# A decoder layer on eight cores: transfers, scaling, bias products and wait order changed, and the last attention job's softmax turned by halves

## The edit

The five vectors come in one transfer with the first x; the bias rows come in one transfer of 12 rows on ScalarE's queue, and the masks on SyncE's queue behind `wo_a`. The rms weight is multiplied into `wb[:, 0:2]` by ScalarE in two operations, before by GpSimd in one. A bias product now multiplies all 128 rows by a 0/1 selector (`group_row`), before three rows by ones. Where an instruction has several waits, their order is turned. The order of work of every engine changes in places. Job (1, 1) turns its maxima, makes scores and subtracts by halves. `centre_a` takes its mean from the first of two statistics.

```diff
-            load(x_in[0][:, :], x[0], x_ld[0])
+            load(first_in[:, :], x0_in, x_ld[0])
...
-            sp.wait_ge(rowfill_ok, 1)
-            for h_ in range(PARTS):
-                load(rowt[h_:P:32, :], rows_in, rows_ld)
...
+            load(mask_u8[:, :], mask_in, mask_ld)
...
-            act.dma_start(vecs[:, :], vecs_in).then_inc(vec_ld, 16)
-            act.dma_start(mask_u8[:, :], mask_in).then_inc(mask_ld, 16)
+            act.wait_ge(rowfill_ok, 1)
+            act.dma_start(rowt[0:ROWS, :], rows_in).then_inc(rows_ld, 16)
...
             def norm_x(b):
+                act.wait_ge(rs_ok[b], OF_X)
                 act.wait_ge(xn_ok[b], 1)
-                act.wait_ge(rs_ok[b], OF_X)
...
+            def scale_weights():
+                act.wait_ge(wqg_ld, 16)
+                act.wait_ge(nwf_ok, 1)
+                for k in range(KC):
+                    ac.activation(wb[:, 0:2, k, :], wb[:, 0:2, k, :], ACT.Copy, scale=nwf[:, k:k + 1]).then_inc(scaled_ok, 1)
...
+            def turned_maxima_half(n, b, j):
+                act.wait_ge(mt_mm[b], n + 1 + j)
+                g = slice(64 * j, 64 * j + 64)
+                ac.activation(nmt[b][g, :], turned(b)[g, :], ACT.Copy).then_inc(mt_sb[b], 1)
...
             centre_x(0)
             norm_x(0)
+            normed_a(0)
             centre_x(1)
...
+            weights(0, 0, 1)
             weights(0, 0, 0)
-            weights(0, 0, 1)
+            scale_weights()
+            keys_b(0)
             values_b(0)
+            values_a(1)
             turned_maxima(0, 1)
-            keys_b(0)
...
             weights(1, 0, 1)
+            turned_maxima_half(1, 1, 0)
+            turned_maxima_half(1, 1, 1)
             gate_b(0)
+            weights(1, 1, 0)
             norm_a(0)
-            turned_maxima(1, 1)
-            weights(1, 1, 0)
             weights(1, 1, 1)
+            centre_b(0)
             gate_b(1)
-            norm_a(1)
-            centre_b(0)
             norm_b(0)
             turned_x2(0)
+            norm_a(1)
...
             maxima(0, 0, 1)
             maxima(0, 0, 0)
+            masks()
             queries_a(1, 0)
-            masks()
...
-            def bias_row(dst, row, cols):
-                g = slice(32 * row, 32 * row + PARTS)
-                mm(dst, ones_bf[g, :], high(rowv[g, :])[:, cols], start=True, stop=False, skip_group_check=True)
+            def bias_row(dst, group, cols, start=True):
+                mm(dst, group_row[:, group, :], high(rowv[:, :])[:, cols], start=start, stop=False, skip_group_check=True)
...
+            def turn_maxima_half(n, b, j):
+                pe.wait_ge(nm_ok[b][j], n + 1)
+                nc.tensor.transpose(turned(b)[64 * j:64 * j + 64, :], nm[b][:, 2 * j:2 * j + 2, :].rearrange("p r h -> p (r h)"),
+                                    identb[:, :]).then_inc(mt_mm[b], 1)
+
+            def scores_half(b, j):
+                for c in range(KC):
+                    for r in (2 * j, 2 * j + 1):
+                        g = slice(32 * r, 32 * r + 32)
+                        mm(S[:, r, c, :, :], k_b[b][g, c, :], q_b[b][g, c, :, :], start=(c == 0), stop=False,
+                           skip_group_check=True)
+
+            def subtract_half(n, b, j):
+                pe.wait_ge(mt_sb[b], n + 1 + j)
+                for hd in range(HP):
+                    for r in (2 * j, 2 * j + 1):
+                        g = slice(32 * r, 32 * r + 32)
+                        last = mm(S[:, r, hd // 2, hd % 2, :], head_row[g, hd, :], nmt[b][g, :], start=False, stop=True,
+                                  skip_group_check=True)
+                last.then_inc(s_mm[b][j], 1)
...
-            keep_clock(bank(3), 9)
+            keep_clock(bank(3), 11)
             turn_x(0)
             first_mask()
-            keep_clock(GA[1], 1)
-            turn_x(1)
             query_a(0, 0)
             key_a(0)
             query_a(0, 1)
+            turn_x(1)
+            value_a(0, 0)
+            first_maxima()
...
             attend(1, 0, 1)
-            gate_b(1, 0)
-            gate_b(0, 1)
-            turn_maxima(1, 1)
-            scores(1, 1)
-            subtract(1, 1)
+            turn_maxima_half(1, 1, 0)
+            scores_half(1, 0)
+            subtract_half(1, 1, 0)
+            turn_maxima_half(1, 1, 1)
+            scores_half(1, 1)
+            subtract_half(1, 1, 1)
             out_b(0)
             attend(1, 1, 0)
             attend(1, 1, 1)
+            gate_b(1, 0)
             gate_b(1, 1)
```

More of the change, by code:

```diff
@@ L36 @@
 PARTS = 3
+GROUPS = 4
+ROWS = PARTS * GROUPS
 ROW = D + BD + NE
@@ L67, in decoder_layer @@
         head_of = sb("head_of", [P, HP])
+        group_of = sb("group_of", [P, GROUPS])
+        part_of = sb("part_of", [P, PARTS])
         below = sb("below", [P, 1])
+        group_row = sb("group_row", [P, GROUPS, P], BF16)
         parity = sb("parity", [P, 2])
-        vecs = sb("vecs", [P, 5 * KC])
+        first_in = sb("first_in", [P, D + 5 * KC])
+        vecs = first_in[:, D:]
         mask_u8 = sb("mask_u8", [P, NB * P + NB], U8)
@@ L89, in decoder_layer @@
         mask_row = sb("mask_row", [P, NB, P], BF16)
-        x_in, xc, xn = (each(n, [P, D]) for n in ("x_in", "xc", "xn"))
+        x_in = [first_in[:, 0:D], sb("x_in1", [P, D])[:, :]]
+        xc, xn = (each(n, [P, D]) for n in ("xc", "xn"))
         c_t = sb("c_t", [P, NB, KC, P])
@@ L121, in decoder_layer @@
         GA, GB = ([G[:, b, i, :] for b in range(NB)] for i in range(2))
-        (vec_ld, mask_ld, rows_ld, kv_ld, wk_ld, wv_ld, woa_ld, wqg_ld, wob_ld, wdn_ld, wup_ld) = (
-            sem(n) for n in "vec_ld mask_ld rows_ld kv_ld wk_ld wv_ld woa_ld wqg_ld wob_ld wdn_ld wup_ld".split())
+        (mask_ld, rows_ld, kv_ld, wk_ld, wv_ld, woa_ld, wqg_ld, wob_ld, wdn_ld, wup_ld) = (
+            sem(n) for n in "mask_ld rows_ld kv_ld wk_ld wv_ld woa_ld wqg_ld wob_ld wdn_ld wup_ld".split())
         x_ld, wq_ld, ones_ok = sems("x_ld wq_ld ones_ok")
@@ L127, in decoder_layer @@
         (warm_ok, rowfill_ok, fill_ok, ident_ok, gneg_ok, pattern_ok, mask_ok, keys_ok, nwf_ok, scaled_ok, head_ok, head_row_ok,
-         part_ok) = (sem(n) for n in "warm_ok rowfill_ok fill_ok ident_ok gneg_ok pattern_ok mask_ok keys_ok nwf_ok scaled_ok "
-                     "head_ok head_row_ok part_ok".split())
+         group_row_ok, part_ok) = (sem(n) for n in "warm_ok rowfill_ok fill_ok ident_ok gneg_ok pattern_ok mask_ok keys_ok nwf_ok scaled_ok "
+                     "head_ok head_row_ok group_row_ok part_ok".split())
         (max_mm, nm_ok, s_mm, e_ok) = half_sems("max_mm nm_ok s_mm e_ok")
@@ L189, in rstd, with select_earlier, norm_a @@
                 gp.tensor_tensor(rs[b][:, :], mv[b][:, 1:2], neg_half[:, :], ALU.pow).then_inc(rs_ok[b], 1)
+            def select_earlier():
+                gp.affine_select(out=earlier_query[:, :], in_=earlier_query[:, :], compare_op=ALU.is_ge, fill=BIG,
+                                 base=-OFF, pattern=[[1, EXT]], channel_multiplier=-1).then_inc(pattern_ok, 1)
+            def norm_a(b):
+                rstd(b, mv_r, rs_r, OF_R)
+                rstd(b, mv_a, rs_a, OF_A)
             def ones_beside(b):
@@ L213, in _ @@
             rstd(0, mv_x, rs_x, OF_X)
-            rstd(1, mv_x, rs_x, OF_X)
-            gp.affine_select(out=earlier_query[:, :], in_=earlier_query[:, :], compare_op=ALU.is_ge, fill=BIG,
-                             base=-OFF, pattern=[[1, EXT]], channel_multiplier=-1).then_inc(pattern_ok, 1)
             ones_beside(0)
             ones_beside(1)
[L219 to L226, removed]
+            select_earlier()
+            rstd(1, mv_x, rs_x, OF_X)
+            norm_a(0)
+            norm_a(1)
+            rstd(0, mv_b, rs_b, OF_B)
+            rstd(1, mv_b, rs_b, OF_B)
+            rstd(0, mv_c, rs_c, OF_C)
+            rstd(1, mv_c, rs_c, OF_C)
         @block.scalar
@@ L261, in spread_heads, with spread_groups @@
                               ACT.Copy).then_inc(head_row_ok, 1)
+            def spread_groups():
+                act.wait_ge(head_ok, 2)
+                ac.activation(group_row[:, :, :], group_of[:, :].unsqueeze(2).to_broadcast([P, GROUPS, P]),
+                              ACT.Copy).then_inc(group_row_ok, 1)
+            def scale_weights():
[3 more added lines that the diff above has]
+                    ac.activation(wb[:, 0:2, k, :], wb[:, 0:2, k, :], ACT.Copy, scale=nwf[:, k:k + 1]).then_inc(scaled_ok, 1)
             def keys_a(b):
@@ L286, in residual_a @@
                 act.wait_ge(vb_sb[b], 1)
-                ac.activation(GA[b][:, HALF:HALF + D], x_in[b][:, :], ACT.Copy).then_inc(vb_sb[b], 1)
+                ac.activation(GA[b][:, HALF:HALF + D], x_in[b], ACT.Copy).then_inc(vb_sb[b], 1)
             def turned_maxima(n, b):
@@ L299, in centre_a @@
             def centre_a(b):
-                act.wait_ge(mv_ok[b], OF_A)
-                below_mean(yc[b], GA[b][:, HALF:HALF + D], mv_a[b][:, 0:1]).then_inc(ya_ok[b], 1)
```

(147 more changed lines are left out.)

39 lines of the change are left out of this document (13 added, 26 removed).

## The computation

```python
# x, ctx: (16, 128, 256); 16 heads of 16; eps as in the calls
x = layernorm(x + attn(x))       # own layernorm, causal self attention, biases on Q, K, V, output
x = layernorm(x + xattn(x, ctx)) # rmsnorm(x)*norm_w; q, k, v; masked keys; out @ wo.T; times sigmoid(xn @ wg.T)
x = layernorm(x + ffn(x))        # router softmax over 8 experts, top 2; gelu(down)*combine, up; and a shared expert
```

## Where the time went without the edit

| what | value |
|---|---|
| three timed runs, median (lowest to highest) | 68.69 us (68.14 to 73.55) |
| the profiled execution's own time | 68.35 us |
| span in it, slowest core | 66.5 us |
| granted clock, mean by core | 0.985 to 1.000 |
| TensorE busy by the page (span 65.8 us) | 55.4 us, 84% |
| VectorE | 36.7 us, 56% |
| ScalarE | 32.3 us, 49% |
| GpSimd | 10.9 us, 17% |
| chain that ended last, by engine | TensorE 61%, VectorE 12%, ScalarE 12%, issue 5%, transfers 4% |

### Profiler output for the unedited kernel

One profiled execution on the slowest core, in us unless ns is written; L12 is line 12 of the kernel. 1 busy time (PEld: TensorE's weight loads), 2 busy tenths in 40 slices (PEclk: granted clock), 3 DMA queues, 4 the chain that ended last, 5 costly groups with the idle time before them and its releaser, 6 DMA issues.

```text
span 65.8 us, 1563 instructions; the slowest of 8 cores (64.2 to 66.5 us)
## 1 busy us (share of the span) xinstructions
PE 55.4 (84%) x593; PEld 36.7 (56%) x593; DVE 36.7 (56%) x118; ACT 32.3 (49%) x69; POOL 10.9 (17%) x27
## 2 busy tenths in 40 slices
PE   3997997999499999995869999799599899999400
PEld 1323992979265766673537666544466376788100
DVE  4472778567879803877901498468458317400700
ACT  0939642217400988306158605655693834651460
POOL 5749000006400006000060000003003000000320
PEclk9999999999999999999999999999999999999995
DMA  0726489999940000000000000000000000000022
GB/s 0 192 92 229 44 294 324 264 303 329 316 163 12 10 0 0 0 0 10 0 0 0 0 0 0 10 0 0 5 0 0 0 0 0 0 0 0 0 80 80
DMA packets 2478, 4.54 MB, mean 69 GB/s; under 512 B 540, under 2 KB 1320, under 8 KB 2472
## 3 DMA queue, kind: packets, MB, share of 16 engines
q1 hardware_dynamic: 2184, 4.42, 21.7%
q10 hardware_dynamic: 288, 0.04, 0.4%
HBM read 4.19 MB, written 0.26 MB: 68 GB/s over the span
## 4 chain that ended last, share of the span: by engine, by line
PE 61%; DVE 12%; ACT 12%; issue 5%; DMA 4%; POOL 2%; DVEq 1%; ACTq 0%; POOLq 0%
PE G L636 8%; PE G L795 6%; DMA x_in<-in_x 4%; PE G L907 4%; DVE nm L477 4%; PE G L838 4%; PE G L832 3%; PE S L767 3%; PE G L874 3%; ACT e L295 3%; PE G L686 3%; DVE mask_row L560 3%; PE S L736 3%; PE G L675 3%; PE S L874 3%
## 5 line engine op out<-in xcount | busy, mean ns | idle before, releaser
L477 DVE TENSOR_REDUCE nm<-S 128x8 bf16<-128x1024 f32 x8 | 9.5, 1220 | 2.8 <-PE S L736 2.8
L649 PE MATMUL S<-ones_bf 128*128 128x512 bf16 x16 | 5.9, 521 | 1.1 <-DVE ones_bf L563 1.1
L295 ACT ACTIVATE e<-S 128x1024 f32<-128x1024 f32 x4 | 3.9, 1020 | 1.8 <-PE S L778 1.8
L295 ACT ACTIVATE e<-S,key_bias 128x1024 f32<-128x1024 f32 x4 | 4.2, 1110 | 0.5 <-PE S L778 0.5
L649 PEld LDWEIGHTS S<-ones_bf 128*128 128x128 bf16 x16 | 1.9, 123 | 3.6 <-issue 1.9
L907 PE MATMUL G<-wup,h_t 128*128 128x256 f32 x16 | 3.8, 379 | 0.0
L189 POOL TENSOR_TENSOR rs_b<-mv_b,neg_half 128x1 f32<-128x1 f32 x2 | 1.1, 548 | 15.5 <-DVE mv_b L443 15.5
L189 POOL TENSOR_TENSOR rs_r<-mv_r,neg_half 128x1 f32<-128x1 f32 x2 | 1.1, 548 | 14.7 <-DVE mv_a L496 14.7
L482 DVE STREAM_TRANSPOSE ut<-G 128x512 f32<-128x512 f32 x4 | 2.8, 701 | 1.0 <-PE G L795 1.0
L198 POOL TENSOR_TENSOR wb<-wb,nwf 128x1024 f32<-128x1024 f32 x1 | 1.9, 1894 | 8.6 <-DMA wb<-in_wb 8.6
L500 DVE TENSOR_TENSOR q_b<-G,parity 128x256 f32<-128x256 f32 x4 | 1.7, 415 | 2.9 <-PE G L832 2.9
(11 more groups left out here) (158 smaller groups left out, 129.1 us busy)
## 6 DMA issues: line engine op xcount, KB each, us to landing
wb<-in_wb SPq DMA_DIRECT2D x2, 512.0 KB, 7.8
wup<-in_wup SPq DMA_DIRECT2D x1, 640.0 KB, 12.1
wdn<-in_wdn SPq DMA_DIRECT2D x1, 584.0 KB, 11.3
x_in<-in_x SPq DMA_DIRECT2D x2, 128.0 KB, 2.7
wq<-in_wq SPq DMA_DIRECT2D x2, 128.0 KB, 4.1
wk<-in_wk SPq DMA_DIRECT2D x1, 256.0 KB, 4.6
wv<-in_wv SPq DMA_DIRECT2D x1, 256.0 KB, 5.5
c_t<-in_ctx SPq DMA_DIRECT2D x1, 256.0 KB, 5.9
```

The source lines that it names most:

```text
L295: ac.activation(e[b][:, 2 * j:2 * j + 2, :, :, :].rearrange("p r c a q -> p (r c a q)"), S[:, 2 * j:2 * j + 2, :, :, :].rearrange("p r c a ...
L477: v.tensor_reduce(nm[b][:, 2 * j:2 * j + 2, 0:HP], S[:, 2 * j:2 * j + 2, :, :, :].rearrange("p r c a k -> p r (c a) k"), op=ALU.max, axis= ...
L649: mm(dst.rearrange("p (n k) -> p n k", k=P), ones_bf[:, :], ones_bf[:, :].unsqueeze(1).to_broadcast([P, 4, P]), start=True, stop=True)
```

## Timing with the edit

New time over old: 0.956, so faster.

The kernel after took 65.22 us, median of four runs (65.10 to 65.51); the kernel before took 68.41 us in the same session. The ratio is 0.956, 95% interval 0.948 to 0.964. One of the four runs of the kernel before was a slow one (73.55 us) and is left out of the ratio, by which the gain is 3.0 us.

A forecast was written before the change was run, and what follows sets the result against it. TensorE was taken to bound the middle and set the end; front 0.8, scaling 0.4, waits 0.6 and last job 0.5 sum to 2.3 us from about 68.6, so 66.3 us, range 64.9 to 67.9.

The forecast's parts named there:

- the bias products: Products adding a bias row, made over 12 rows in the prediction's wording: counted as 0.
- the 0.5 us of the turn of x2: Last job's end: the second sequence's normalisation (0.50 us) leaves the chain ahead of the turn of x2, 0.5 us gained.
- the 0.6 us of waits: TensorE starts behind two waits cost 0.14 us, behind one 0.04; some eight on the chain give 0.6 us.
- The last job by halves: Last job: exponentials can start 0.5 us earlier, but a 0.50 us normalisation between halves leaves the second ending as before.
- The front: Before the first query product: one warming product dropped, the second sequence's turn put behind, 0.8 us gained.
- The scaling: Weight scaling moved from GpSimd to ScalarE ends a VectorE stall; about 0.5 us reaches TensorE, counted as 0.4 us.
- the new transfers: The changed transfers: counted as 0.

## Looking back

### Why the time fell by about 3 us, and why the prediction was right in its range and wrong in several steps

**The main cause is the bias products, which the prediction counted as 0.** That step failed. The kernel makes ten products that add a bias row, six of them in the feed-forward part. Each took its operands from 3 of 128 partitions, in the feed-forward part between products over all 128. With these products alone changed to 128 rows the kernel before fell from 68.9 to 66.75 us, ratio 0.971 (0.962 to 0.980), which is 2.0 us; with these products alone changed back to 12 rows the kernel after rose from a ratio of 0.956 to 0.981, which is 1.7 us. The whole gain, by its ratio, is 3.0 us. Put back, the six products of the feed-forward part cost 1.33 us together and the four others 0.4 us. The cost was not in the product's own work but at its edges, as the chain of the kernel before shows on its slowest core (start us, us to the next start, what):

```profile
50.54 0.21 PE S L641
50.75 0.63 PE S L874 x2
51.38 0.45 PE G L874 x2
```

L641 is the bias product over 3 rows, the first L874 is the product right behind it, and the second L874 is a like product behind that one. Over 128 rows the same first pair took 0.11 and 0.43 us. So the product behind a few-row product started 0.10 us later, and the one behind that another 0.20 us later. This could be read ahead: two equal groups of L874 stood beside each other, 0.63 us behind a bias product and 0.45 us behind another L874.

The timelines show where the 0.3 us go. PEld is the weight load of a product. Here is a bias product and the product behind it, first over 3 rows (kernel before, core 1), then over 128 (kernel after, core 2), both 48 to 60 us:

```profile
50.47 0.09 PEld L641 LDWEIGHTS S<-rowv,ones_bf 3*128 3x128 bf16 x1 [0.33 <-issue]
50.47 0.28 PE L641 MATMUL S<-rowv,ones_bf 3*128 3x256 bf16 x1
50.68 0.30 PEld L874 LDWEIGHTS S<-wdn,t 128*128 128x128 f32 x2
50.68 0.70 PE L874 MATMUL S<-wdn,t 128*128 128x256 f32 x2
...
52.62 0.10 PEld L663 LDWEIGHTS S<-rowv,group_row 128*128 128x128 bf16 x1
52.83 0.28 PE L663 MATMUL S<-rowv,group_row 128*128 128x256 bf16 x1
52.83 0.30 PEld L912 LDWEIGHTS S<-wdn,t 128*128 128x128 f32 x2
52.95 0.59 PE L912 MATMUL S<-wdn,t 128*128 128x256 f32 x2
53.38 0.60 PE L940 MATMUL G<-wup,h_t 73*128 73x256 f32 x2
```

The bias product is recorded at 0.28 us in both. Over 128 rows its weights are loaded 0.21 us ahead of it, and the weights of the next product while it runs, 0.12 us ahead of that product. Over 3 rows neither load stands ahead of its product: the first comes after 0.33 us without a load, the second 0.21 us behind the start of the bias product. The last row is a product over 73 rows in the same surroundings (L940), which took 0.43 us to the next start like one over 128 rows. So it is not partial rows as such: 3 and 12 rows paid, 73 did not, and what lies between no run shows. The Trainium skill, "TensorEngine Tiling (Array Packing)", section "Key Properties", says that changing the tiling mode, not just the tile, drains TensorE; by that rule, if a product over so few rows counts as another mode, the array empties on each side of it, and the trace agrees with 0.3 us for the pair. No run here separates a drain from weight loads that could not be made ahead.

**What else was changed brought 0.1 us behind the second turn of maxima.** From that turn to the end of the last normalisation, all eight cores of a kernel agree within 0.1 us, so small sums can be read there. The kernel before took 42.26 us, with its bias products alone widened 40.84, and the kernel after 40.75. The forecast had the 0.5 us of the turn of x2 and most of the 0.6 us of waits in this stretch.

**The last job by halves: foreseen, near zero.** The prediction said that the second half of the exponentials would end as before, since a normalisation of 0.50 us was put between the halves. From the third job's turn of maxima to the last exponential's end the kernel before took 7.71 + 3.70 = 11.41 us and the kernel after 11.39 us; that the third and fourth turn lie closer and the rest longer is only the earlier turn of the first half. With the job made whole again the kernel after took 65.75 us at a ratio of 0.956, the same as with the halves. The halves alone ended this stretch 0.26 us earlier and the way to the turn of x2 was 0.07 us shorter, and the feed-forward stage then took 12.69 us in place of 12.46, which gave 0.23 us of it back: 0.10 us in all.

**The turn of x2 half a microsecond earlier: it came, and was worth nothing at the end.** The normalisation of the second sequence left the chain and the stretch from the last exponential to the turn of x2 fell from 3.22 to 2.67 us, by 0.55, as forecast (0.5). But with the order of work of the kernel before and 128-row bias products, the next stage took 12.39 us, with the new order 12.69 us. From the third job's turn to the end of the work the kernel before with 128-row bias products took 29.9 us, and the kernel after with the old order of waits also 29.9 us. What these two differ in there is in the main the order of work, the halves among it, so that order brings nothing. The forecast took a hand-off reached earlier for an end reached earlier.

**The waits: over-sized.** The prediction counted some eight starts on the chain that would each become 0.1 us shorter, 0.6 us in all. The chain of the kernel before holds five starts of 0.12 to 0.14 us on TensorE, four of them behind the second turn of maxima. With the order of waits put back the kernel took 66.18 us, ratio 0.965 (0.955 to 0.974), too wide to size it; in the trace the stretch from the second turn of maxima to the end of the work grew by 0.21 us. A start of 0.14 us on TensorE became 0.04 though it still stands behind two waits: the order of the two counts, with the one that is met last put first, and not their number, as the prediction had it. Behind the last statistics the new order of waits costs 0.12 us (2.90 us before, 3.02 after, 2.90 with the old order). There ScalarE's last two normalisations now wait first for the root and then for the centred values, which come last. In the chain of the kernel after, core 2, 0.08 us stand between the end of the centring and the normalisation (L240), with an entry of ScalarE's sequencer (ACTq); in the chain of the kernel before it is 0.02 us without that entry:

```profile
59.48 0.02 issue
59.51 0.02 ACTq L385
59.52 0.04 issue
59.57 0.51 ACT o_out L240
```

**The front: the size was right, but not as a gain of every core.** The prediction counted 0.8 us for dropping one warming product and turning the second sequence later. With both put back the kernel took 66.23 us, ratio 0.969 (0.962 to 0.975) against 0.956: 0.8 us. The trace shows less in the middle, 0.43 us of the median core, and more on slow cores: the stretch took 2.3 us on three of eight. What was left out is that two more warming products stand ahead of all: the first turn of x starts at 5.72 us by the median core and not at 5.16, which takes 0.56 us back. So the first query product starts at 6.86 us by the median core and had started at 6.70; on the slowest core it starts at 6.91 and had started at 7.95 us.

**The scaling: the stall is real, the reason for its end was wrong.** GpSimd's operation of 1.89 us held up VectorE on five of eight cores of the kernel before. Here are one core with the stall and one without, from their timelines, 12 to 22 us (core 2, then core 6):

```profile
15.34 1.89 POOL L198 TENSOR_TENSOR wb<-wb,nwf 128x1024 f32<-128x1024 f32 x1 [8.61 <-DMA wb<-in_wb]
15.34 2.17 DVE L560 TENSOR_SCALAR mask_row<-mask_u,any_valid 128x128 bf16<-128x128 uint8 x2
...
14.74 0.48 DVE L560 TENSOR_SCALAR mask_row<-mask_u,any_valid 128x128 bf16<-128x128 uint8 x2
15.03 1.93 POOL L198 TENSOR_TENSOR wb<-wb,nwf 128x1024 f32<-128x1024 f32 x1 [8.05 <-DMA wb<-in_wb]
15.78 0.48 DVE L462 SCALAR_TENSOR_TENSOR q_a<-G,vecs,parity 128x256 f32<-128x256 f32 x1 [0.57 <-PE G L666]
```

A pair that takes 0.48 us alone took 2.17 us beside it, on another core an operation on 128x2 values took 1.39 us in place of 0.16, and a VectorE operation that reads PSUM beside it took its usual 0.48. The stage between the first two turns of maxima took 7.13 to 7.19 us on the three cores without the stall and 7.38 to 8.17 us on those with it; in the kernel after it took 7.43 to 7.49 on all. The stall is not the only thing that moves this stage: in the kernel before with 128-row bias products it took 7.96 us on a core without the stall and 7.07 on the one core that had it. The prediction credited 0.4 us to the move of the scaling to ScalarE. With the scaling put back on GpSimd the small operation still took 0.16 us, because the mask work now begins before the weights land; the time was 65.89 us, ratio 0.963 (0.955 to 0.971), not told apart from the kernel after. So 0.4 us is neither shown nor refuted. The Trainium skill, "GPSIMD Engine Reference", section "Specifications", says that GpSimd shares its SBUF interfaces with VectorE and names VectorE instructions in a 2-port perf mode or with two SBUF inputs; the trace agrees for the 1.39 us operation, which has two, and shows 2.17 us for one with a tensor and a per-partition scalar, of which no run here shows the mode.

**The sum.** The forecast had 1.2 us ahead of the second turn of maxima (0.8 front, 0.4 scaling), 1.1 us mostly behind it (0.6 waits, 0.5 at x2) and 0 for the bias products, 2.3 us. Measured are 3.0 us: 1.7 to 2.0 us for the bias products, 0.1 us for all else behind that turn, and so 0.9 to 1.2 us for all else ahead of it. That last part is a gain of the slow cores. The median core reached the turn at 20.30 us with only the bias products of the kernel before widened, and at 20.27 us in the kernel after; the slowest core at 21.67 and 20.29 us, each in one execution. Late transfers, the stall and the second sequence's turn ahead of the first query may each have held a core back there, and no run shares that part out: the new transfers, which the prediction counted as 0 too, were never put back alone, nor the earlier place of the mask work. The time fell inside the range partly by luck, as a cost of 1.7 to 2.0 us that was left out and about 1.0 us counted too much behind that turn met.

### What to carry to other kernels

A tiny product over a few partitions between full ones is paid at both its edges: compare the same product behind it and elsewhere, and if they differ, widen the small one with zeros. An early start of one stage is a gain only if the next stage's own waits move with it, so compare stage lengths as well as starting times. Where an instruction has two waits, put the one that is met last first, and look on each engine which that is. Where the slowest of eight cores is timed, an occasional stall counts more than its median says.

### What the runs showed of the hardware that was not expected

- A bias product over 12 rows and the product behind it took 0.21 + 0.63 us, over 128 rows 0.11 + 0.43 us, with the same count of columns. A product over 73 rows took 0.43 us to the next start, like one over 128.
- The order of two waits ahead of one TensorE instruction changes its start by 0.10 us (0.14 against 0.04 us), and ahead of a ScalarE instruction by 0.06 us (0.08 against 0.02 us). It is shorter when the wait that is met last comes first.
- A GpSimd operation of 1.9 us stretched two VectorE operations from 0.48 to 2.17 us together, and left one that reads PSUM at 0.48 us.
